# A second, unread product of 256 two-byte columns behind every item of the typed sums of a graph network

## The diff under test

In both typed sums the program gets one more bank, `ps_idle`. Behind each item's product PE multiplies the two-byte 128 x 128 identity by itself, repeated twice (256 columns), and writes the result into that bank. Nothing reads it, and the product signals no semaphore.

```diff
@@ typed_sum_stage
         else:
             ps_coef = c.psum("ps_coef", [P, ORDERS * SPAN])
+        ps_idle = c.psum("ps_idle", [P, 2, P])
         arrived = k.arrived
@@ step(i, at), in the block of PE
                     nc.tensor.matmul(ps[:, bass.ds(slot, P)], select[:, parity, u, :], rows[:, bass.ds(place, D)],
                                      start=False, stop=False, skip_group_check=True).then_inc(multiplied, 1)
+                    nc.tensor.matmul(ps_idle[:, :, :], k.ident16[:, :], k.ident16[:, None, :].to_broadcast([P, 2, P]),
+                                     start=True, stop=True)
```

## The program it belongs to

```python
seg = jnp.concatenate([edge_type * n + edge_index[0], (edge_type + R) * n + edge_index[1]])
srcs = jnp.concatenate([edge_index[1], edge_index[0]])
...
for l in range(N_LAYERS):          # two
    W, b = (rgcn_weights[l], rgcn_biases[l])
    agg = jax.ops.segment_sum(output[srcs], seg, num_segments=2 * R * n)
    agg = agg.reshape(2 * R, n, -1)
    hidden = output @ W[-1] + b[-1]
    for r in range(R):
        for inv in (0, 1):
            s = r + R * inv
            msum = agg[s] @ W[s] + count[s] * b[s]
            hidden = 2.0 * (hidden + msum) / cnt[s]
    if l + 1 < N_LAYERS:
        hidden = jax.nn.relu(hidden)
    output = hidden
```

## Where the time went without the edit

| | before |
|---|---|
| time, median of 3 runs | 4850.62 us (4847.59 to 4853.79) |
| profiled execution, its own time | 4846.37 us |
| its span | 4845.1 us |
| mean granted TensorE clock | 0.796 |
| busy: PE, PE weight load | 3643.2 us (75%), 2355.5 us (49%) |
| busy: VectorE (DVE), GpSimd (POOL) | 2385.5 us (49%), 2042.5 us (42%) |
| busy: ScalarE (ACT) | 921.1 us (19%) |
| products of the typed sums (L2191), both layers | 3328 records, 946.4 us busy |
| first and last of them | 2755.9 and 4671.8 us |

### Its profile

How to read it: one execution, slowest core, us unless ns; L and a number is a source line. 1 busy time by engine, 2 the same in 40 slices (tenths; PEclk the granted TensorE clock), 3 DMA queues, 4 the chain that set the end, 5 groups by cost and what they waited for, 6 DMA issues and landing times. The chain is left out here.

```text
span 4845.1 us, 59354 instructions
## 1 busy us (share of the span) xinstructions
PE 3643.2 (75%) x16873; PEld 2355.5 (49%) x16874; DVE 2385.5 (49%) x3841; ACT 921.1 (19%) x2606; POOL 2042.5 (42%) x2228
## 2 busy tenths in 40 slices
PE   6979776899999989999899366666669354444469
PEld 3545432475555445555556255555556243333345
DVE  8979888218888731011337344444447342222221
ACT  4848567040000031111210000000000000000011
POOL 0000011006777401011015667777754677777740
PEclk8979898999999999999999556555559675555569
DMA  3000045618888646266266312222216222222224
GB/s 140 0 1 0 0 163 213 185 76 279 294 294 291 204 143 221 88 220 220 74 226 244 101 44 53 52 52 53 53 38 235 90 53 53 53 52 52 53 68 165
DMA packets 168585, 593.27 MB, mean 122 GB/s; under 512 B 47568, under 2 KB 59441, under 8 KB 168060
## 3 DMA queue, kind: packets, MB, share of 16 engines
q0 software_dynamic: 97200, 308.78, 20.9%
q1 hardware_dynamic: 70854, 282.16, 16.4%
q10 hardware_dynamic: 390, 0.60, 0.0%
HBM read 445.10 MB, written 146.27 MB: 122 GB/s over the span
## 5 line engine op out<-in xcount | busy, mean ns | idle before, releaser
L2191 PE MATMUL ps_sum_rgcn<-gathered_rgcn,select_sum_rgcn 128*128 x3328 | 946.4, 433 | 487.5 <-SPq L2083 415.4
L2191 PEld LDWEIGHTS ps_sum_rgcn<-gathered_rgcn,select_sum_rgcn 128*128 128x128 f32 x3328 | 747.9, 303 | 545.7 <-issue 544.6
L2108 POOL DMA_INDIRECT gathered_rgcn<-by_dst,row x782 | 739.6, 946 | 238.4 <-issue 228.1
L2108 POOL DMA_INDIRECT gathered_rgcn<-by_src,row x558 | 527.7, 946 | 214.7 <-issue 157.0
L697 PE MATMUL ps_sum_arma<-gathered_sum_arma,select_sum_arma 128*128 128x384 f32 x1664 | 552.6, 491 | 18.5 <-DMA gathered_sum_arma<-arma,other 15.5
L683 POOL DMA_INDIRECT gathered_sum_arma<-arma,other x416 | 394.5, 948 | 394.0 <-POOLq L761 227.4
L1664 PE MATMUL ps_sum_arma<-pair_counts_sum_arma,parts_sum_arma 128*128 128x448 f16 x2625 | 520.4, 354 | 5.0 <-DMA pair_counts_sum_arma<-pairs 5.0
L2117 PE MATMUL ps_turn_sum_rgcn<-ident,one_hot_sum_rgcn 128*128 128x128 bf16 x832 | 239.9, 296 | 277.0 <-issue 273.9
L697 PEld LDWEIGHTS ps_sum_arma<-gathered_sum_arma,select_sum_arma 128*128 128x128 f32 x1664 | 308.3, 190 | 262.6 <-issue 60.0
L731 DVE TENSOR_TENSOR acc_arma_end<-acc_arma_end,ps_sum_arma 128x768 f32 x416 | 397.0, 954 | 56.1 <-PE ps_sum_arma L697 36.3
L2267 DVE TENSOR_TENSOR select_sum_rgcn<-one_hot_sum_rgcn,ps_coef_sum_rgcn 128x2048 f32<-128x2048 bf16 x52 | 119.0, 2288 | 576.2 <-PE ps_sum_rgcn L2191 576.1
(11 more groups left out here) (444 smaller groups left out, 5459.3 us busy)
## 6 DMA issues: line engine op xcount, KB each, us to landing
pair_counts_sum_arma<-pairs SPq DMA_DIRECT2D x125, 800.0 KB, 4.4
by_src<-rows_rgcn_tables SPq DMA_DIRECT2D x50, 576.0 KB, 3.8
by_dst<-rows_rgcn_tables SPq DMA_DIRECT2D x50, 576.0 KB, 3.6
exact<-whole_pairs SPq DMA_DIRECT2D x25, 800.0 KB, 3.4
pairs<-whole_pairs POOLq DMA_DIRECT2D x25, 800.0 KB, 5.3
pair_counts_sum_x<-pairs SPq DMA_DIRECT2D x25, 800.0 KB, 4.5
pair_counts_sum_gcn<-pairs SPq DMA_DIRECT2D x25, 800.0 KB, 4.5
air_counts_sum_neighbour<-pairs SPq DMA_DIRECT2D x25, 800.0 KB, 4.4
```

The lines of the kernel that those rows point to most:

```text
L2108: nc.gpsimd.indirect_dma_start(got[:, n % PLACES, :], None, table, bass.IndirectOffsetOnAxis(ap=o.row[:, n % C:n % C + 1], axis=0)).then_i ...
L2191: nc.tensor.matmul(ps[:, bass.ds(slot, P)], select[:, parity, u, :], rows[:, bass.ds(place, D)], start=False, stop=False, skip_group_check ...
```

## Forecast, written ahead of the run

The first layer's closed loop of PE and VectorE was taken as the bound, the second layer as paced by GpSimd. Of 155 us at the low clock half came back, leaving 70 us over 4850: 4920 us, range 4865 to 5005.

## Timing with the edit

Run time went up by 0.91%.

| | before | after |
|---|---|---|
| time, median | 4850.06 us (8 runs) | 4893.47 us (7 runs, 4887.96 to 4898.27) |
| ratio | | 1.0091 (95% interval 1.0080 to 1.0102) |
| mean granted TensorE clock | 0.796 | 0.855 |
| opening of the first layer's sum to opening of the second's | 2734.4 to 3828.2: 1093.8 us | 2741.9 to 3882.5: 1140.6 us |
| opening of the second layer's sum to its last product | 3828.2 to 4671.8: 843.6 us | 3882.5 to 4725.3: 842.8 us |

The kernel became 43 us slower, with a higher granted clock. The stretch from the opening of the first layer's sum to the opening of the second's grew by 46.8 us; the second layer's sum did not grow. The means of the last three rows are worked out from the starts in the timeline, over 49 steps of each trace.

What follows compares the result with a forecast made beforehand.

Steps and rivals of the forecast that it cites:

- closed loop: First layer's sum: PE's first eight items take 5.5 us, then VectorE's work and PE's register loads 11.8 us.
- paced by GpSimd's gathers: Second layer: GpSimd alone sets the pace; 0.25 us more of PE in 1.25 us adds nothing.
- The cost of a product: Each item in the typed sums: 256 added columns cost about 0.21 us at 1.2 GHz; the weight load should hide.
- The second half of a step: First layer: about 7.4 us grows to some 9.1 against 7.8 us left, so up to 1.3 us more may show.
- 1.7 us a step: First half of each first-layer step: 1.7 us added to the loop where the clock stays low.
- 3.0 us and 155: First layer, clock never rising: 3.0 us in each of 52 steps, 155 us.
- took half back: First layer: denser work raises the clock sooner and more often; half the penalty returns, leaving 1.4 us a step, 70 us.
- the other side: First layer: clock holds over the gap, first eight items 4.1 us, not 5.5; 4775 us; faster by over 0.2%: 0.1.

## Looking back

### Why the prediction was right in its direction and range, and too high in its size

**Where the kernel is bound.** The prediction took the first layer's sum for a closed loop (PE's first eight items, then VectorE's work and PE's register loads) and the second layer's for paced by GpSimd's gathers. Both hold. The stretch that holds the first layer's sum grew from 1093.8 to 1140.6 us; the second layer's sum took 843.6 us before and 842.8 after. With the added products in the second layer alone the kernel took 4841.65 us beside 4842.85 for the kernel before (ratio 0.9998, 0.9988 to 1.0008).

**The main cause.** The loss comes from the products behind the first eight items of each of the first layer's 52 steps, and from them alone. They lengthen the time from the start of a step to VectorE's copy from 6.06 to 6.96 us, and 52 times 0.90 us are 47 us, the whole growth of the stage. With products only there the kernel took 4889.53 us (ratio 1.0090, 1.0073 to 1.0107), as much as with all of them (4893.47, ratio 1.0091, 1.0080 to 1.0102). With products only behind the last eight items it took 4842.62 us, as much as without any.

**The cost of a product.** Forecast 0.21 us at the lower clock, with its weight load hidden. Measured 0.21: an item went from 0.75 to 0.96 us. Right. The prediction called it an estimate from the 0.78 us of two four-byte products, but showed no working, and that number alone does not lead to 0.21.

**The second half of a step: the term that failed.** The prediction let up to 1.3 us more show there, since PE's second half of some 9.1 us would outlast the 7.8 us before the register loads. It cost nothing: in both traces 11.75 us pass on average from the copy to the next start, and with products in the second halves alone 11.76. Two things were missing. After the change the clock had risen by the second half of every step, so that half never took 9.1 us: PE's last product ended some 2.4 us before VectorE's next one-hot rows were ready, earlier than before the change, when it ended some 0.5 us ahead of them in most steps. And even a late second half costs nothing up to the lateness measured: the prediction laid PE's last products and its register loads one behind the other, but the sequencer runs ahead. With products behind the last eight items alone, a second half that ended 0.84 us after VectorE's rows were ready was followed by the next step 3.96 us after those rows, no later than before the change. So only the 1.7 us a step (8 times 0.21) of the first half, 88 us in all, were at stake, and not 3.0 us and 155.

**The clock gives part back.** The prediction took half back, 1.6 of 3.0 us a step, and said that the clock would rise sooner and more often but fall again in each gap. The direction is right: the granted clock in 200 us of the stage went from 0.59 to 0.78, and between 2740 and 3660 us it rose about 48 times for about 20 before. It fell in every gap (6.5 us idle ahead of each step). The share came close: about 0.8 of the 1.7 us came back, and 0.90 were left where the prediction had 1.4. But one half was a guess that no row stood behind, and that it came close is luck. With 0.90 us a step the stage grew by 47 us where some 70 were forecast. The term of the second half makes the difference: half of the 1.7 us alone, 52 times, would have been 44.

**A step that was not typical.** The prediction took 5.5 us for the first eight items and 17.4 us for a step from one step in which the clock had risen before the copy; over 49 steps the means are 6.06 and 17.81 us. The sum of the loss does not use them; the 5.5 us went into the price of the other side.

**The gap decides what the clock can give.** The other side of the prediction was that the clock would hold over the gap, the first eight items would take 4.1 us and the kernel 4775 us. The change did not bring that, as it puts nothing into the gap. With no product behind the items and 17 unread products of 512 columns between the steps instead, the clock stood at 0.94 between 3100 and 3300 us, the first half took 3.5 us on average, the period 15.5 us, and the kernel 4774.20 us (ratio 0.9862, 0.9837 to 0.9888). That this is the 4775 us of the prediction is chance: the first half shrank more than it said, and from about 3400 us on the gathers were the bound, with 25.9 us of waiting for them in 100. The Trainium skill, "TensorE: Matmul & The Clock Gate", section "HAM oscillation — how this bites in real kernels", tells of a loop whose wait throttles PE again, so that every pass starts slow; the traces here agree: the step before the change that follows a gap of 7.33 us opened at the lower clock though the one ahead of it had ended at the upper (its item products took 0.47 us before the gap, 0.79 and 0.78 behind it), and after the change every step did so, behind gaps of 6.5 us.

**What is not settled.** After the change the first halves alternate between 6.4 and 7.5 us: in one step the items turn fast some 5 us behind its start, in the next some 7. Why it alternates was not tried.

### What to carry to other kernels

Unread work that is to keep TensorE's clock up belongs where the engine stands idle, not beside the work that is waited for: here it cost 47 us behind the items of the loop's first half, and in the gap, with wider products and none behind the items, it saved 66 us of the stage. A higher granted clock and a shorter busy time are no gain by themselves; ask first which half of the loop someone waits for. In a loop over two engines time each leg from hand-over to hand-over in the trace: the leg that stayed constant here (11.75 us) showed where the added work was free.

### What the runs showed of the hardware that was not expected

- The loads of registers at the head of a step cost about 4 us of the sequencer (3.96 and 4.05 us from VectorE's rows to PE's first product, 4.0 on average in the traces before and after), and they overlap with products that PE has still queued: a gap of 3.11 us was enough for 3.96 us of loads.
- In the second layer the unread products raised the granted clock from 0.51 to 0.66 in 200 us at no cost and at no gain.
